# A Mamba mixer stage on one core: broadcast of B as one fp32r matmul, state sum two states behind with three product buffers, next unit's chain moved

## The chip, the cores and the metric

The kernel runs on one NeuronCore of a Trainium2 chip. The metric is the device time of one execution in microseconds (us); the time before is the median of three runs.

## What is computed

The reference is a chain of five stages over 16 samples of 256 tokens with 128 channels: a convolutional token stage, a bidirectional Mamba mixer, an expert-choice layer, an attention layer and a layer of 64 small experts. The change touches the mixer alone. Cut to what matters, it computes for each of two directions (forward, and backward on the flipped sequence):

```python
xz = x @ in_w.T;  xi, z = split(xz)
xi = silu(depthwise_conv4(xi) + conv_b)
dt, B, C = split(xi @ xproj_w.T, [8, 24])        # 8 + 16 + 16 rows
delta = softplus(dt @ dt_w.T + dt_b)
h[t] = exp(delta * A) * h[t-1] + delta * B[t] * xi[t]     # 16 states per channel
y[t] = sum over the 16 states of h[t] * C[t]
out = ((y + xi * D) * silu(z)) @ out_w.T
```

The two outputs are concatenated and go through a fusion matmul; the sum with x is normalised.

## The kernel before

`mixer_stage` cuts the 4096 tokens into 8 tiles of 512 (two samples). A **unit** `u = 2 T + d` is one tile in one direction; there are 16 units. The 256 inner channels lie as 2 x 128 partitions (`CH` = 2), so that most tensors are 128 x 1024. In a unit the 16 states `n` follow one another, and every engine has an order written out by hand per state, in `unit` of its block; a common `drive` calls them. Per state:

- PE `bcast` (L871 to 877) spreads row n of B over 128 partitions into `Bb[n % 2]`, a matmul of fp32 with a column of the 16 x 16 identity `eye` against the first 16 rows of `x40[d]`, the projected rows (16 of B, 16 of C, 8 of dt).
- DVE `to_state` (L1127) makes `dbx` = `du` x `Bb` in PSUM, and `scan` (L1136) the recurrence `hs[n % 4]`.
- ACT `decay` (L1031) makes `dA[d][n % 3]` = exp(`dl` x A), for the state n once scan n - 3 is done.
- POOL `from_state` (L787) multiplies the state by the broadcast row of C: `hc[n % 2]`.
- PE `ysum` (L879 to 885) adds `hc` into `PY` with two fp32 identity matmuls.

PE's own order in state n is: `bcast` of state n + 1, then whatever else belongs to this n, then `ysum` of state n - 1:

```python
if n > 0:
    ysum(u, n - 1)
elif not (isinstance(u, int) and u == 0):
    ysum(u - 1, S - 1)
```

Besides, while unit u runs, the inputs of unit u + 1 are made at states set by four tables (`PE_AT`, `ACT_AT`, `DVE_AT`, `POOL_AT`): PE `conv` in four halves at n = 0, 1, 3, 4; ACT `silu` at 5; PE `xproj` at 5; ACT `x40_copy` at 7; PE `dt` at 6; ACT `softplus` at 8 and `log` at 9; POOL `poly` (three pairs of multiply-add L740 and multiply L744) at 8, 9, 10; DVE `blend` (L1111) at 12; POOL `delta` (L752 `dl`, L755 `du`) at 12; PE `z` at 8 and ACT `silu_z` at 10. The previous unit's output is finished in the first states: DVE `post` (L1145) after scan 1 waits for its last `ysum`, POOL `gate` follows. In every second unit the tail of the previous tile runs too: output matmuls, transposes, the moments (L557, L564), `tail_shift` (L1162) and the scaling on ACT (L1055).

SP writes the C rows of `x40[d]` to DRAM and reads them back spread over the partitions, in four parts of four states.

Of the kernel before, what the change touches and what calls it, by code (L numbers as in the profile page):

```python
# [586 lines left out]
def mixer_stage(nc, a, R, XT, ident, c_dram):  # L587
# [6 lines left out]
    NDA, NHS, NHC = 3, 4, 2  # L594
# [3 lines left out]
    with ExitStack() as ctx:  # L598
# [81 lines left out]
        def _(sp):  # L680
            for dst, src in ((inw[:, :, :], a["inw"]), (mcol[:, :, :, :], a["mcol"]), (alog[:, :, :, :], a["alog"]),
                             (xpw[:, :, :, :], a["xpw"]), (outw[:, :, :], a["outw"]), (fusw[:, :, :], a["fusw"]),
                             (fusb[:, :], a["fusb"]), (gb[:, :, :], a["mix_gb"].partition_broadcast(P)),
                             (eye[:, :], a["eye3"][0:S, 0:S]),
# [5 lines left out]
            def spread(v, d):  # L690
# [19 lines left out]
        def _(pool):  # L710
# [17 lines left out]
            TERMS = ((-0.25, 1.0 / 3), (1.0, -0.5), (1.0, 1.0))  # L728

            def poly(v, i):  # L730

                if i == 0:
                    pool.wait_ge(s["exp_u"], v + 1)
                    if not isinstance(v, int) or v >= 1:
                        pool.wait_ge(s["log1p_done"], v)
                else:
                    pool.wait_ge(s["poly_chain"], 6 * v + 2 * i)
# [41 lines left out]
            def from_state(u, d, n):  # L779
# [1845 lines left out]
```

## Time and profile before

| | |
|---|---|
| three runs | 3718.29, 3719.46, 3722.21 us, median 3719.46 |
| profiled execution, its own time | 3736.96 us |
| its span | 3735.0 us |
| busy, share of the span | PE 89%, DVE 62%, POOL 52%, ACT 46% |
| mean granted TensorE clock | 0.922 of full speed |
| mixer's states, first `dbx` to last `hs` | 744.0 to 1948.0 us |

The profile is of one execution, about 0.5% longer than the median of the runs. Busy shares are over all five stages; the mixer is the third of the span in which the change acts. An fp32 matmul shows as two MATMUL records. Idle time of an engine is given with what ended it.

### The profile page before, as it was taken

Reading aid. Unit: us, or ns where it says so; the run is one execution under the profiler, and the core shown is the slowest. Engines: PE = TensorE matmul, PEld = TensorE weight load, DVE = VectorE, ACT = ScalarE, POOL = GpSimd, SP = SyncE. Lnnn points to the kernel's source line nnn. Section 1 sums busy time; section 2 is a strip of 40 time slices with the busy share of each in tenths; the row PEclk is TensorE's granted clock in tenths of the full one; section 3 lists DMA queues with packets and bytes.
Section 4 is the critical chain, followed back from the end, with each engine's and each line's share of the span. In section 5 each row is a group of like instructions: output and inputs, shape, how many; then the busy total and the mean of one; then the engine's idle time right before and its main releaser. Section 6 shows DMA issues by size and latency. Waiting matters only on the chain. (4 is left out here: it accounts for less than half of the span.)

```text
span 3735.0 us, 42817 instructions
## 1 busy us (share of the span) xinstructions
PE 3309.7 (89%) x12159; PEld 1753.2 (47%) x12159; DVE 2313.9 (62%) x3871; ACT 1709.3 (46%) x2996; POOL 1936.4 (52%) x1477
## 2 busy tenths in 40 slices
PE   8788886399999998999977999979999987999999
PEld 3343433133333333333325655545555655777777
DVE  1688887388878778887872242234444436666665
ACT  0355553245544554455523543434444434555554
POOL 0688885377867778777762000012222224555555
PEclk9899998589979889988887999989999998999999
DMA  1000000111111111111101231100000006545453
GB/s 29 0 9 5 8 4 0 70 46 68 57 46 57 57 57 57 57 53 60 50 18 47 69 59 32 23 26 10 6 9 6 9 7 134 117 109 118 106 116 77
DMA packets 66597, 176.22 MB, mean 47 GB/s; under 512 B 6601, under 2 KB 11337, under 8 KB 57889
## 3 DMA queue, kind: packets, MB, share of 16 engines
q1 hardware_dynamic: 66464, 174.65, 17.3%
q8 instruction: 60, 0.98, 0.1%
q14 instruction: 73, 0.59, 0.1%
HBM read 170.83 MB, written 3.80 MB: 47 GB/s over the span
## 5 line engine op out<-in xcount | busy, mean ns | idle before, releaser
L787 POOL TENSOR_TENSOR hc<-hs,Cs 128x1024 f32<-128x1024 f32 x256 | 616.4, 2414 | 282.1 <-DVE hs L1136 161.7
L884 PE MATMUL PY<-hc,ident 128*128 128x512 f32 x1024 | 582.5, 697 | 86.7 <-POOL hc L787 82.7
L1136 DVE TENSOR_TENSOR_SCAN hs<-dA,dbx 128x1024 f32<-128x1024 f32 x256 | 585.4, 2287 | 27.8 <-ACT dA L1031 4.0
L2248 POOL TENSOR_TENSOR x_sw<-x_s,x_W 128x512 f32<-128x512 f32 x256 | 330.9, 1294 | 298.3 <-ACT x_s L2378 281.5
L1031 ACT ACTIVATE dA<-dl,negA 128x510 f32<-128x510 f32 x512 | 334.6, 710 | 325.8 <-DVE hs L1136 285.6
L1127 DVE TENSOR_TENSOR dbx<-du,Bb 128x1024 f32<-128x1024 f32 x256 | 314.8, 1230 | 163.8 <-PE Bb L876 141.3
L884 PEld LDWEIGHTS PY<-hc,ident 128*128 128x128 f32 x1024 | 203.5, 214 | 422.9 <-issue 259.1
L876 PE MATMUL Bb<-x,eye_s 16*128 16x512 f32 x512 | 321.0, 710 | 9.2 <-DVE dbx L1127 9.2
L2488 DVE TENSOR_TENSOR x_hl<-xhf,x_hh 128x512 fp32r<-128x512 f32 x272 | 187.8, 690 | 201.2 <-ACT x_hh L2385 201.2
L1779 POOL TENSOR_TENSOR mixn<-mix,ri 128x256 f32<-128x256 f32 x128 | 79.0, 617 | 441.5 <-DVE ri L2050 441.5
L2385 ACT ACTIVATE x_hh<-xhf 128x512 fp32r<-128x512 f32 x272 | 162.5, 597 | 289.4 <-DVE xhf L2482 284.5
L1495 ACT ACTIVATE hb<-ePH,e_b 128x512 f32<-128x512 f32 x256 | 175.6, 688 | 235.6 <-PE ePH L1379 234.8
L1390 PE MATMUL ePO<-hb,e_w 128*128 128x512 f32 x512 | 237.3, 592 | 0.0
L1980 ACT ACTIVATE ex<-aPL,nm 128x256 f32<-128x256 f32 x256 | 118.9, 469 | 177.2 <-DVE nm L2044 161.3
L876 PEld LDWEIGHTS Bb<-x,eye_s 16*128 16x128 f32 x512 | 83.0, 201 | 241.5 <-issue 184.6
L265 PE MATMUL PO<-g,w 128*128 128x512 f32 x384 | 186.9, 625 | 3.3 <-ACT g L367 2.4
L2482 DVE TENSOR_TENSOR xhf<-x_sw,xP 128x512 f32<-128x512 f32 x256 | 175.6, 686 | 13.4 <-POOL x_sw L2248 12.3
L256 PE MATMUL PH<-y,w 128*128 128x512 f32 x384 | 177.5, 599 | 0.9 <-ACT y L349 0.9
L367 ACT ACTIVATE g<-PH,b 128x512 f32<-128x512 f32 x192 | 117.9, 685 | 113.7 <-PE PH L256 113.7
L2378 ACT ACTIVATE x_s<-xP 128x512 f32<-128x512 f32 x272 | 161.6, 595 | 1.7 <-PE xP L2295 0.9
L483 DVE SCALAR_TENSOR_TENSOR cv<-HP,dww,cv 128x512 f32<-128x512 f32 x192 | 155.1, 808 | 9.2 <-DVE cv L483 2.1
L1864 PE MATMUL aPA<-mixn,ex 128*128 128x128 f32 x1024 | 139.6, 279 | 23.1 <-DVE aT L2057 21.6
(277 smaller groups left out, 6467.8 us busy)
## 6 DMA issues: line engine op xcount, KB each, us to landing
Cs<-state_out_rows SPq DMA_DIRECT2D x64, 1024.0 KB, 4.7
x_W<-gate_rows SPq DMA_DIRECT2D x128, 512.0 KB, 6.5
wb<-token_weights SPq DMA_DIRECT2D x7, 2048.0 KB, 15.7
araw<-in_x_up SPq DMA_DIRECT2D x16, 272.0 KB, 2.7
w<-in_tok_w SPq DMA_DIRECT2D x16, 192.0 KB, 2.4
x_raw<-in_x_w SPq DMA_DIRECT2D x8, 272.0 KB, 6.7
wb<-in_e_w SPq DMA_DIRECT2D x1, 2048.0 KB, 8.1
e_w<-in_e_w SPq DMA_DIRECT2D x1, 2048.0 KB, 13.5
```

The lines of the kernel that those rows point to most:

```text
L256: mm = nc.tensor.matmul(PH[:, f, :], w1[wi][:, f * P:(f + 1) * P], y[t % 2][:, :], start=True, stop=True)
L265: mm = nc.tensor.matmul(PO[:, :], w2[wi][:, f, :], g[t % 2][:, f, :], start=(f == 0), stop=(f == FC - 1))
L787: nc.gpsimd.tensor_tensor(hc[n % NHC][:, :, :], hs[n % NHS][:, :, :], c_row, ALU.mult).then_inc(s["hc_ready"], 1)
L876: nc.tensor.matmul(Bb[n % 2][:, :], eye[:, n:n + 1].to_broadcast([S, P]), x40[d][0:S, :], start=True, stop=True).then_inc(s["bcast_done"], 1)
L884: nc.tensor.matmul(PY[c][:, :], ident[:, :], hc[n % NHC][:, c, :], start=(n == 0), stop=(n == S - 1)).then_inc(s["y_step"], 1)
L1031: ins = nc.scalar.activation(dst[:, :, lo:lo + L - 1], src[:, :, lo:lo + L - 1], ACT.Exp, scale=negA[:, d, c, n:n + 1])
L1127: nc.vector.tensor_tensor(dbx[:, :, :], du[d][:, :, :], Bb[n % 2][:, :].unsqueeze(1).to_broadcast([P, CH, TOK]), ALU.mult).then_inc(s["dbx ...
L1136: nc.vector.tensor_tensor_scan(order(d, flat(hs[n % NHS])), order(d, flat(dA[d][n % NDA])), order(d, flat(dbx)), 0.0, ALU.mult, ALU.add).t ...
L1390: mm = nc.tensor.matmul(PO[i][:, :], w2[:, e, f, :], hb[i][:, f, :], start=(f == 0), stop=(f == FC - 1))
L1495: nc.scalar.activation(hb[i][:, f, :], PH[:, f, :], ACT.Gelu, bias=b1[:, e, f:f + 1]).then_inc(s["gelu_done"], 1)
L2248: nc.gpsimd.tensor_tensor(sw[c % 2][:, :], s1[c % 2][:, :], W[c // PER % RING][:, c % PER, :], ALU.mult).then_inc(s["weighted"], 1)
L2488: nc.vector.tensor_tensor(hl[c % 2][:, :], hf[c % 2][:, :], hh[c % 2][:, :], ALU.subtract).then_inc(s["hidden_split"], 1)
```

## The change

- `x40` becomes one buffer. Behind its copy ACT makes a second one of the 32 rows of B and C, rounded to fp32r, in `rows[d][0:32]`; DVE's new `low` (after scan 7) writes the remainder of B to `rows[d][32:48]`. The broadcast is now one fp32r matmul of 48 rows (high part, the C rows against zeros of the identity, low part).
- `ysum` runs two states behind (`LAG` = 2) and there are three `hc` buffers (`NHC` = 3), the last state's product in buffer 1 (`buf`).
- The first multiply-add of the polynomial goes from POOL to ACT (at the start of `log`); `silu` on ACT goes from state 5 to 6; POOL's polynomial starts at 7 and is spread over four states; `du` is made one state after `dl`.
- `silu` waits for `post_done` and `du_ready` in place of `yb_ready`; `shift1` goes from state 1 to 2. To make room, `ln` is one buffer and `Wc` takes the place of `outw`.

```diff
-    NDA, NHS, NHC = 3, 4, 2
+    NDA, NHS, NHC, LAG = 3, 4, 3, 2
...
+        eyer = m.sb("eye_r", [BC + S, S], F32R)
+        Wc = outw[:, :, :].rearrange("p d (c e) -> p d c e", c=CH)
...
-        x40 = [m.sb(f"x40_{d}", [XR, TOK]) for d in range(2)]
+        x40 = m.sb("x40", [XR, TOK])
+        rows = [m.sb(f"rows{d}", [BC + S, TOK], F32R) for d in range(2)]
...
-        ACT_AT = {"apply1": 4, "silu": 5, "x40": 7, "softplus": 8, "log": 9, "zs": 10, "apply2": 12, "copy": 13, "store": 15}
-        DVE_AT = {"post": 1, "blend": 12, "stats1": 15, "shift1": 1, "stats2": 6, "shift2": 9}
-        POOL_AT = {"gate": 2, "gain": 3, "root2": 6, "poly": 8, "delta": 12}
+        ACT_AT = {"apply1": 4, "silu": 6, "x40": 7, "softplus": 8, "log": 9, "zs": 10, "apply2": 12, "copy": 13, "store": 15}
+        DVE_AT = {"post": 1, "low": 7, "blend": 12, "stats1": 15, "shift1": 2, "stats2": 6, "shift2": 9}
+        POOL_AT = {"gate": 2, "gain": 3, "root2": 6, "poly": 7, "delta": 12, "du": 13}
...
+        def buf(u, n):
+
+            return n % NHC if n < S - 1 else 1
...
-                if not isinstance(u, int) or step >= NHC:
-                    pool.wait_ge(s["y_step"], CH * (step - NHC + 1))
+                gap = {0: 4, 1: 2, 2: 4, S - 1: 2}.get(n, NHC)
+                if not isinstance(u, int) or u > 0 or n >= NHC:
+                    pool.wait_ge(s["y_step"], CH * (step - gap + 1))
...
-                pe.wait_ge(s["x40_ready"], v + 1)
+                pe.wait_ge(s["high_ready"], v + 1)
...
             def bcast(u, d, n):
                 if n == 0:
-                    pe.wait_ge(s["x40_ready"], u + 1)
+                    pe.wait_ge(s["rows_ready"], u + 1)
                 if not isinstance(u, int) or S * u + n - 1 > 0:
                     pe.wait_ge(s["dbx_ready"], S * u + n - 1)
-                nc.tensor.matmul(Bb[n % 2][:, :], eye[:, n:n + 1].to_broadcast([S, P]), x40[d][0:S, :], start=True, stop=True
+                nc.tensor.matmul(Bb[n % 2][:, :], eyer[:, n:n + 1].to_broadcast([BC + S, P]), rows[d][:, :], start=True, stop=True
...
-                    if n > 0:
-                        ysum(u, n - 1)
+                    if n >= LAG:
+                        ysum(u, n - LAG)
                     elif not (isinstance(u, int) and u == 0):
-                        ysum(u - 1, S - 1)
+                        ysum(u - 1, S + n - LAG)
...
-                    act.wait_ge(s["yb_ready"], v - 1)
+                    act.wait_ge(s["post_done"], v - 1)
+                    act.wait_ge(s["du_ready"], v - 1)
...
-                nc.scalar.activation(x40[d][:, :], PI[0][0:XR, :], ACT.Copy).then_inc(s["x40_ready"], 1)
+                nc.scalar.activation(x40[:, :], PI[0][0:XR, :], ACT.Copy).then_inc(s["x40_ready"], 1)
+                nc.scalar.activation(rows[d][0:BC, :], PI[0][0:BC, :], ACT.Copy).then_inc(s["high_ready"], 1)
...
             def log(v):
                 act.wait_ge(s["exp_u"], v + 1)
+                nc.scalar.activation(pp[:, :, :], eu[:, :, :], ACT.Identity, bias=third[:, 0:1], scale=-0.25
+                                     ).then_inc(s["poly_chain"], 1)
...
+            def low(v, d):
+
+                dve.wait_ge(s["high_ready"], v + 1)
+                nc.vector.tensor_tensor(rows[d][BC:BC + S, :], x40[0:S, :], rows[d][0:S, :], ALU.subtract
+                                        ).then_inc(s["rows_ready"], 1)
```

How the order moves, at two places. First **PE**, states 8 to 12 of the unit u = 4 (names carry buffer numbers); before:

```order
L853 MATMUL PI1<-XT,inw 128x512
L884 MATMUL PY0<-hc1,ident 128x512
L884 MATMUL PY1<-hc1,ident 128x512
L876 MATMUL Bb0<-x40_1,eye_s 128x512
L884 MATMUL PY0<-hc0,ident 128x512
L884 MATMUL PY1<-hc0,ident 128x512
L876 MATMUL Bb1<-x40_1,eye_s 128x512
```

and with the change:

```order
L904 MATMUL PY0<-hc0,ident 128x512
L904 MATMUL PY1<-hc0,ident 128x512
L896 MATMUL Bb0<-rows1,eye_r 128x512
L904 MATMUL PY0<-hc1,ident 128x512
L904 MATMUL PY1<-hc1,ident 128x512
L896 MATMUL Bb1<-rows1,eye_r 128x512
L904 MATMUL PY0<-hc2,ident 128x512
```

The alternation stays; the product summed between two broadcasts is one state older and comes from three buffers in turn.

Second **POOL**, from the last states of one unit's inputs (`dl`, `du`) over a whole unit to the next pair; before:

```order
L752 TENSOR_TENSOR dl<-rv,lw 128x1024
L755 TENSOR_TENSOR du<-dl,xs 128x1024
L787 TENSOR_TENSOR hc<-hs,Cs 128x1024 x9
L740 TENSOR_SCALAR pp<-eu 128x1024
L744 TENSOR_TENSOR pp<-pp,eu 128x1024
L787 TENSOR_TENSOR hc<-hs,Cs 128x1024
L740 TENSOR_SCALAR pp<-pp 128x1024
L744 TENSOR_TENSOR pp<-pp,eu 128x1024
L787 TENSOR_TENSOR hc<-hs,Cs 128x1024
L740 TENSOR_SCALAR pp<-pp 128x1024
L744 TENSOR_TENSOR pp<-pp,eu 128x1024
L787 TENSOR_TENSOR hc<-hs,Cs 128x1024 x2
```

and with the change:

```order
L795 TENSOR_TENSOR hc<-hs,Cs 128x1024 x8
L748 TENSOR_TENSOR pp<-pp,eu 128x1024
L795 TENSOR_TENSOR hc<-hs,Cs 128x1024
L742 TENSOR_SCALAR pp<-pp 128x1024
L795 TENSOR_TENSOR hc<-hs,Cs 128x1024
L748 TENSOR_TENSOR pp<-pp,eu 128x1024
L795 TENSOR_TENSOR hc<-hs,Cs 128x1024
L742 TENSOR_SCALAR pp<-pp 128x1024
L748 TENSOR_TENSOR pp<-pp,eu 128x1024
L795 TENSOR_TENSOR hc<-hs,Cs 128x1024 x2
L755 TENSOR_TENSOR dl<-rv,lw 128x1024
L795 TENSOR_TENSOR hc<-hs,Cs 128x1024
```

Before, three states in a row carry a multiply-add and a multiply each; now one multiply-add is gone and the other five operations are spread over four states, with a product between `dl` and `du`.

## Rows read from the trace of the kernel before

**Rows 1.** Page, costliest groups: count, busy us, mean ns, idle before.

```profile
L787 POOL TENSOR_TENSOR hc<-hs,Cs 128x1024 f32<-128x1024 f32 x256 | 616.4, 2414 | 282.1 <-DVE hs L1136 161.7
```

**Rows 2.** One line each: ns min/median/max, first and last start in us.

```profile
L1127 DVE TENSOR_TENSOR dbx<-du,Bb x256: 1214/1229/1294, 744.0 to 1944.4; 128x1024 f32<-128x1024 f32 x128
...
L1136 DVE TENSOR_TENSOR_SCAN hs<-dA,dbx x256: 2285/2287/2290, 745.4 to 1945.7; 128x1024 f32<-128x1024 f32 x128
```

**Rows 3.** Busy us (x count) PE, PEld, DVE, ACT, POOL; granted clock; DMA share, GB/s.

```profile
745.00:1945.00 1200.00, 1116.43 (x2066) 374.42 (x2066) 988.17 (x682) 601.83 (x847) 908.31 (x439) 0.87 0.14 53
1303.30:1316.90 13.60, 13.60 (x16) 4.22 (x15) 7.93 (x6) 11.13 (x14) 7.84 (x4) 0.51 0.21 87
```

**Rows 4.** Waits, 808 to 1870 us: total us, times, longest.

```profile
DVE dbx L1127 <- PE Bb L876: 128.8, 88, 4.2
POOL hc L787 <- PE PY L884: 109.0, 46, 5.0
...
DVE lw L1111 <- POOL pp L744: 15.2, 9, 2.6
```

**Rows 5.** Timeline, full clock: start, us, what.

```profile
1319.44 1.98 PE L884 MATMUL PY<-hc,ident 128*128 128x512 f32 x4
1321.36 1.12 PE L876 MATMUL Bb<-x,eye_s 16*128 16x512 f32 x2
1322.41 1.98 PE L884 MATMUL PY<-hc,ident 128*128 128x512 f32 x4
```

**Rows 6.** Timeline, half clock.

```profile
1305.30 2.07 PE L876 MATMUL Bb<-x,eye_s 16*128 16x512 f32 x2
...
1311.01 1.22 PE L876 MATMUL Bb<-x,eye_s 16*128 16x512 f32 x1
```

**Rows 7.** Timeline, DVE: plain state, then state with `blend`.

```profile
1326.97 1.23 DVE L1127 TENSOR_TENSOR dbx<-du,Bb 128x1024 f32<-128x1024 f32 x1
...
1330.50 3.28 DVE L1111 COPY_PREDICATED lw<-small,pp 128x1024 f32<-128x1024 int32 x1
1333.67 1.24 DVE L1127 TENSOR_TENSOR dbx<-du,Bb 128x1024 f32<-128x1024 f32 x1
```

**Rows 8.** Timeline, DVE: start of the plain state before; state with `post`.

```profile
1323.26 1.23 DVE L1127 TENSOR_TENSOR dbx<-du,Bb 128x1024 f32<-128x1024 f32 x1
...
1349.94 1.23 DVE L1127 TENSOR_TENSOR dbx<-du,Bb 128x1024 f32<-128x1024 f32 x1
...
1354.86 1.22 DVE L1127 TENSOR_TENSOR dbx<-du,Bb 128x1024 f32<-128x1024 f32 x1
```

**Rows 9.** Timeline, DVE: state with the moments.

```profile
1295.62 1.23 DVE L1127 TENSOR_TENSOR dbx<-du,Bb 128x1024 f32<-128x1024 f32 x1 [0.86 <-PE Bb L876]
...
1300.42 1.23 DVE L1127 TENSOR_TENSOR dbx<-du,Bb 128x1024 f32<-128x1024 f32 x1
```

**Rows 10.** Timeline of the experts stage: fp32r matmuls in a row.

```profile
3401.14 0.39 PE L2295 MATMUL xP<-x_xl,x_up_high 128*128 128x512 f32 x1
3401.37 0.40 PE L2303 MATMUL xP<-x_xh,x_up_high 128*128 128x512 f32 x1
```

**Rows 11.** DVE operations on two SBUF operands: ns min/median/max.

```profile
L2488 DVE TENSOR_TENSOR x_hl<-xhf,x_hh x272: 672/691/695, 3099.7 to 3728.1; 128x512 fp32r<-128x512 f32 x136
...
L1111 DVE COPY_PREDICATED lw<-small,pp x16: 1293/3394/3436, 737.9 to 1862.9; 128x1024 f32<-128x1024 int32 x16
...
L1162 DVE SCALAR_TENSOR_TENSOR mnmr<-mmv,mrs x16: 135/526/1330, 971.4 to 1972.2; 128x4 f32<-128x4 f32 x16
```

**Rows 12.** Timeline, POOL beside the `blend` of rows 7.

```profile
1330.20 5.75 POOL L787 TENSOR_TENSOR hc<-hs,Cs 128x1024 f32<-128x1024 f32 x2
```

**Rows 13.** ACT, ns min/median/max: a function table load, `small`, the `x40` copy.

```profile
L1018 ACT ACT_TABLE_LOAD  x16: 1283/1283/1283, 726.6 to 1839.5; - x16
...
L1019 ACT ACTIVATE small<-eu,edge x16: 1132/1133/1135, 728.8 to 1841.7; 128x1024 f32<-128x1024 f32 x16
...
L1002 ACT ACTIVATE x<-PI x16: 590/590/591, 719.1 to 1829.9; 40x512 f32<-40x512 f32 x16
```

More of the change, by code:

```diff
@@ L634, in mixer_stage @@
         nmr = [m.sb(f"mnmr{i}", [P, SUB]) for i in range(2)]
-        ln = [m.sb(f"mln{i}", [P, SUB, P]) for i in range(2)]
+        ln = m.sb("mln", [P, SUB, P])
         eps = m.sb("meps", [P, SUB])
@@ L726, in _, with poly_add, poly_times @@
             ins.then_inc(s["taps_ready"], 1)
[L728 to L737, printed above, removed]
+            TERMS = (None, (1.0, -0.5), (1.0, 1.0))
+            def poly_add(v, i):
+                pool.wait_ge(s["poly_chain"], 6 * v + 2 * i)
                 apart(pool)
-                x = eu if i == 0 else pp
-                nc.gpsimd.tensor_scalar(pp[:, :, :], x[:, :, :], *TERMS[i], ALU.mult, ALU.add
+                nc.gpsimd.tensor_scalar(pp[:, :, :], pp[:, :, :], *TERMS[i], ALU.mult, ALU.add
                                         ).then_inc(s["poly_chain"], 1)
+            def poly_times(v, i):
                 pool.wait_ge(s["poly_chain"], 6 * v + 2 * i + 1)
@@ L883, in ysum @@
                 for c in range(CH):
-                    nc.tensor.matmul(PY[c][:, :], ident[:, :], hc[n % NHC][:, c, :], start=(n == 0), stop=(n == S - 1)
+                    nc.tensor.matmul(PY[c][:, :], ident[:, :], hc[buf(u, n)][:, c, :], start=(n == 0), stop=(n == S - 1)
                                      ).then_inc(s["y_step"], 1)
@@ L974, in _ @@
             nc.scalar.activation(negA[:, :, :, :], alog[:, :, :, :], ACT.Copy, scale=-1.0).then_inc(s["negA_ready"], 1)
+            nc.scalar.activation(eyer[:, :], eye[:, :], ACT.Copy).then_inc(s["eye_ready"], 1)
             act.wait_ge(s["wc_done"], 1)
[L976 removed]
+            nc.scalar.activation(outw[:, :, :].rearrange("p d e -> p (d e)"), PI[0][:, :], ACT.Copy
                                  ).then_inc(s["wc_ready"], 1)
@@ L1047, in apply @@
                     if not isinstance(T, int) or T >= 1:
-                        act.wait_ge(s["gain_chain"], 3 * T)
+                        act.wait_ge(s["x_turned"], T)
                 else:
                     src = R[:, tile_subs(T), :]
-                    if not isinstance(T, int) or T >= 1:
-                        act.wait_ge(s["x_turned"], T)
                 apart(act)
                 for j in range(SUB):
-                    ins = nc.scalar.activation(ln[i][:, j, :], src[:, j, :], ACT.Identity,
+                    ins = nc.scalar.activation(ln[:, j, :], src[:, j, :], ACT.Identity,
                                                bias=nmr[i][:, j:j + 1], scale=rs[i][:, j:j + 1])
@@ L1165, in prologue @@
             def prologue():
+                low(0, 0)
                 blend(0)
@@ L1183, in unit @@
                             tail_shift(T - 1, 1)
+                    if has_next and n == DVE_AT["low"]:
+                        low(u + 1, 1 - d)
                     if has_next and n == DVE_AT["blend"]:
```

52 lines of the change are left out of this document (35 added, 17 removed).

## Prediction

> **What bounds the kernel now.** I began with the page's groups, cut the mixer out of the span with the line views, and then read how its cycle of states is paced. The states run from 744.0 to 1945.7 + 2.3 = 1948.0 us [rows 2]: 1204 us for 256 states in 16 units. POOL's product is the largest group but idles 282 us before it [rows 1], so POOL is not full. In the same stretch PE is busy 1116 of 1200 us, DVE 988, POOL 908, ACT 602, and the granted clock is 0.87 of full [rows 3]. With only two levels, 1.2 and 2.4 GHz, a mean of 0.87 means that about a quarter of the stretch ran at 1.2. DVE's largest wait is on PE's broadcast of B (129 us), POOL waits 109 us for PE to free a product buffer, and the blend waits 15 us for POOL's polynomial [rows 4]. So the recurrence on DVE would set the pace, and PE, in order and at times at half clock, holds it up.
>
> DVE's own pace in a plain state is 1326.97 - 1323.26 = 3.71 us [rows 7, 8]. PE's plain state, one broadcast and one sum, takes 1322.41 - 1319.44 = 2.97 us at full clock [rows 5], but 1311.01 - 1305.30 = 5.71 us at half [rows 6], and one extra group of PE (half a conv pair, projection, dt, z) adds another 1.9 or 3.7 us, since it is as many matmuls as a sum.
>
> **DVE's floor before.** 256 plain states: 256 x 3.71 = 950 us. A state with `post` takes 1354.86 - 1349.94 = 4.92 us [rows 8], 1.2 more; 15 times, 18 us. A state with the blend takes 1333.67 - 1326.97 = 6.70 us [rows 7], 3.0 more; 15 times, 45 us. The moments take 1300.42 - 1295.62 = 4.80 us in place of 3.71 [rows 9], 1.1 more, twice per tile in 7 tiles, 15 us; the shift (median 0.53 us [rows 11]) 14 times, 7 us. Together 1035 us. The stage lasts 1204, so **169 us are stalls** of DVE, 10.6 a unit. These are what the change can win.
>
> **The broadcast as fp32r.** An fp32r matmul of 512 columns follows the last after 3401.37 - 3401.14 = 0.23 us at full clock [rows 10]; the fp32 pair of the broadcast occupies PE for about 1.05 us with its start [rows 5]. The rows of the experts have 128 rows in the array and this one 48, so I bound the new broadcast by 0.23 (nothing but the stream) and 0.45 us (with the start that the fp32 one shows, some 0.2). I take 0.4: a plain state on PE falls from 2.97 to 2.3 us at full clock and from 5.7 to 4.4 at half. A unit has 16 of them: 10 us less work for PE at full clock. At half clock PE is still slower than DVE, but by 0.7 us a state and no longer by 2.0.
>
> **Sum two behind, three products.** It costs no instruction. A broadcast now stands behind a sum whose product is a state older, so PE can be some 5 us late before DVE sees it: `Bb` for state n + 2 is asked for when `dbx` n is done and needed a scan, a `dbx` and a scan later. POOL's 109 us of waits for a buffer go; they were on the path only through the broadcasts behind them.
>
> **POOL's chain.** One multiply-add less, and the other five operations over four states. Before, POOL fell behind by three states' work at the blend; now each polynomial state carries at most a multiply and once a multiply-add as well. I expect the blend's 15 us of waits to be gone. The extra work on ACT, an activation of 1.1 us like `small` and a copy of 0.6 [rows 13], falls where ACT is already busy 11.1 of 13.6 us [rows 3]. Laid out by hand from scan 3: silu one state later, two table loads of 1.3 us around it, the projection, both copies, dt, softplus, log: decay 11 comes about 0.8 us after DVE wants it. I charge 0.8 us a unit, 15 times, **12 us**; bounds 0 (the chain is early enough) and 5 (both matmul groups of the chain at half clock).
>
> **`low` on DVE.** New on the very engine that is to set the pace, 15 times in the stretch. The nearest row is the same operation, a subtraction of two SBUF operands to fp32r with 512 elements a partition: 0.69 us, never above 0.70, also where POOL was running [rows 11]. I take 0.7 x 15 = **10.5 us**. The other bound is the blend: 1.29 us in the prologue, when POOL is idle, 3.4 us in the other 15 units [rows 11], and in [rows 7, 12] it ends about 1.3 us after the POOL product that it had found running (1332.5), while POOL's next product takes 3.4 us for 2.35. The shift too takes 0.14 us or up to 1.33. If `low` does that, it starts behind scan 7 together with the product that the same scan releases, waits for its 2.35 us, and costs 3.0.
> The Trainium skill (SBUF — State Buffer, Who interferes with whom) says that a Vector instruction with two SBUF inputs and a GpSimd instruction reading SBUF exclude each other for a whole instruction, whoever starts first. The blend and the shift agree with it (3.4 against 1.29 us), the subtraction of the experts does not (0.69 us always). By it `low` would cost 3.0; I keep the nearest row and make the other a rival.
>
> **Edges of a unit.** The last sum of a unit now comes in PE's state 1, behind a second broadcast and a second conv half, and `post` still asks for it after scan 1. At full clock it is ready about 0.3 us before. If the clock is low there (PE idles at the blend just before), a conv half and a sum cost 1.9 us more each, 3.8 together; I take that for half of the units, 1.9 us each. For a projection and a dt that fall into a slow stretch I add 0.8. Together 2.7 x 15 = **40 us** of stalls that stay, bounds 0 and 8 a unit. Prologue: one more copy, 1 us.
>
> **Sum.** 1035 + 10.5 + 12 + 40 + 1 = 1099 us for the 1204 of now: **105 us less**. Against the profiled execution's 3737 that is 3632; against the median of the runs (17.5 less than the profiled one), **3614 us**. The other four stages are untouched.
>
> **Rivals.** The measurement can tell 0.2% (7.4 us) from no change.
>
> 1. *`low` is held by POOL's product.* +2.3 us a unit, 34.5 us, of which the 12 us for ACT's lateness go again, since DVE is then later than the chain: net 22 more, **3637**. For it: blend and shift. Against: the experts' subtraction. Chance 0.22.
> 2. *The chain of the next unit is late in every unit.* Projection and dt at half clock (3.8 us) and ACT near full: 5.5 us a unit in place of the 1.6 charged, 3.9 x 15 = 59 more, **3673**. For it: ACT's 82% in that stretch and dt behind a second copy. Chance 0.14.
> 3. *No stalls are left.* The lag takes them all in: 52 us less, **3562**. For it: PE would have 10 us less work in every unit. Chance 0.12.
> 4. *The clock stays down: slower than before.* Place: the plain states 9 to 15, where PE at full clock would work 2.3 of 3.71 us. In 1303 to 1317 the clock was at half (0.51) though PE was recorded busy throughout [rows 3], so busy records alone do not hold it up, and idling can only make it worse. PE's work in a unit at full clock is about 16 x 2.3 + 7 x 1.9 + 3 (tail) = 53 us; it meets the 75 us (1204 / 16) of today when 42% of the time is at half clock, and beyond that PE is the bound and the kernel slower. At 50% a unit takes 80 us: 16 x 4.5 = 72 more than now, **3791**. Against it: at half clock PE works 4.4 us per state and so without pause, and today's slow stretches end in such work. Chance 0.05.
>    The Trainium skill (TensorE: Matmul & The Clock Gate, What's actually happening) calls the low clock the default which activity releases; by that rule taking work from PE speaks against this change. The trace's quarter at half clock, with PE recorded 93% busy, is at least no argument against it.
> 5. *It does nothing:* PE's waits were not on the path, **3719**. Against it the 129 us of DVE's waits [rows 4]. Chance 0.03.
>
> The forecast itself, 3590 to 3630, has 0.44. **Range:** from 3570, nearly at the case without stalls, to 3675, which takes in the held `low` and the late chain; it leaves out the slower case, the null and most of rival 3. Faster by over 0.2%: 0.44 + 0.22 + 0.14 + 0.12 = 0.92; within 0.2% 0.03; slower 0.05.
>
> **What the profile after would show.** `dbx`'s first start to the last scan's end near 1099 us, the clock mean over the mixer above 0.87; DVE's wait on `Bb` at a quarter of 129 us or less, POOL's wait on PE for a buffer nearly gone; the broadcast one MATMUL record a state, the next sum within 0.45 us of it; `low` at 0.7 us (or up to 3.0, rival 1); waits of `post` on PE, some 2 us a unit. A wait of scans on `dA` in states 10 and 11 is rival 2; a clock mean under 0.8 is rival 4. I am wrong if DVE's plain state isn't 3.71 us or if most of the 169 us stays with all these waits gone.

## The result and the profile after

| | before | after |
|---|---|---|
| median (range) of four runs each | 3720.84 us (3718.29 to 3729.4) | 3573.93 us (3567.46 to 3590.24) |
| profiled execution, its span | 3736.96, 3735.0 us | 3568.95, 3567.2 us |
| first `dbx` to the end of the last `hs` | 1203.9 us (744.0 to 1948.0) | 1050.2 us (724.7 to 1774.9) |
| of that at half clock | 303 us | 151 us |

The ratio is 0.9595, 95% interval 0.9558 to 0.9633: 147 us less, where 105 were forecast. The stage of states alone lost 153.7 us. Below, every comparison of parts goes by this stage, because what runs ahead of the mixer, which no edit touches, ends at different times in different executions: the first `dbx` stands at 744.0 before, at 724.7 after, and between 723.8 (e11) and 756.8 us (e6) over all the kernels here. That is more than several of the edits are worth. The stage has a weakness of its own: each kernel was profiled once, so it comes from one execution, and nothing here says how far it varies. The table of all runs therefore gives both differences, of the stage and of the medians. What lies behind the last scan took 1787 us before and 1792 after.

In the views below `bcast` is L896, `ysum` L904, `dbx` L1160, the scan L1169, `low` L1137, `blend` L1144, `dl` and `du` L755 and L762, POOL's polynomial L742 (multiply-add) and L748 (multiply), `post` L1178. The page's group of POOL's product, as [rows 1]: count, busy us, mean ns, idle before it.

```profile
L795 POOL TENSOR_TENSOR hc<-hs,Cs 128x1024 f32<-128x1024 f32 x256 | 623.8, 2443 | 142.8 <-DVE hs L1169 135.3
```

The idle time in front of it is halved, and nearly all of it is now waiting for a scan. The two operations of DVE's recurrence, as [rows 2] (ns min/median/max, first and last start), have kept their durations:

```profile
L1160 DVE TENSOR_TENSOR dbx<-du,Bb x256: 1203/1229/1302, 724.7 to 1771.3; 128x1024 f32<-128x1024 f32 x128
```

```profile
L1169 DVE TENSOR_TENSOR_SCAN hs<-dA,dbx x256: 2285/2286/2290, 726.0 to 1772.6; 128x1024 f32<-128x1024 f32 x128
```

The whole stage in one window, as [rows 3] (busy us and count of PE, PEld, DVE, ACT, POOL; granted clock, DMA share, GB/s):

```profile
724.70:1774.90 1050.20, 890.63 (x1815) 330.22 (x1816) 989.44 (x698) 624.67 (x879) 899.98 (x424) 0.93 0.17 61
```

DVE works 989 of 1050 us, as many as before in 1204; PE lost 227 us of work, some of it because the same matmuls ran at the higher of its two clocks. Waits from 790 to 1700 us (total us, times, longest), as [rows 4]; that is 13.7 units, where the 808 to 1870 us of [rows 4] are 13.9:

```profile
PE PY L904 <- DVE yb L1178: 30.0, 14, 3.1
...
DVE hs L1169 <- ACT dA L1060: 10.0, 20, 1.4
...
POOL hc L795 <- PE PY L904: 6.1, 4, 1.7
...
DVE dbx L1160 <- PE Bb L896: 4.8, 10, 0.6
...
DVE yb L1178 <- PE PY L904: 1.0, 4, 0.4
```

DVE's wait for the broadcast fell from 128.8 to 4.8 us, POOL's for a product buffer from 109.0 to 6.1, and the blend's for POOL's polynomial is gone. `post` (`yb`) hardly waits, 1.0 us in all: PE waits for `post`, 30.0 us. The plain state of DVE, and the broadcast on PE with what follows it, as [rows 7, 5]:

```profile
1139.48 1.23 DVE L1160 TENSOR_TENSOR dbx<-du,Bb 128x1024 f32<-128x1024 f32 x1
1140.80 2.29 DVE L1169 TENSOR_TENSOR_SCAN hs<-dA,dbx 128x1024 f32<-128x1024 f32 x1
1143.19 1.23 DVE L1160 TENSOR_TENSOR dbx<-du,Bb 128x1024 f32<-128x1024 f32 x1
1144.51 2.29 DVE L1169 TENSOR_TENSOR_SCAN hs<-dA,dbx 128x1024 f32<-128x1024 f32 x1
1146.83 0.68 DVE L1137 TENSOR_TENSOR rows<-x,rows 16x512 fp32r<-16x512 f32 x1
1147.44 1.21 DVE L1160 TENSOR_TENSOR dbx<-du,Bb 128x1024 f32<-128x1024 f32 x1
```

```profile
1201.39 0.50 PE L896 MATMUL Bb<-rows,eye_r 48*128 48x512 f32 x1
1201.83 1.97 PE L864 MATMUL PI<-XT,m_cw 128*128 x4
```

3.71 us from `dbx` to `dbx` stands, `low` adds 1147.44 - 1143.19 - 3.71 = 0.54, and the broadcast takes 1201.83 - 1201.39 = 0.44 us. The two operations of DVE that the prediction priced by [rows 11], in ns min/median/max:

```profile
L1137 DVE TENSOR_TENSOR rows<-x,rows x16: 681/681/682, 700.6 to 1678.8; 16x512 fp32r<-16x512 f32 x16
```

```profile
L1144 DVE COPY_PREDICATED lw<-small,pp x16: 1293/3328/3440, 718.5 to 1698.0; 128x1024 f32<-128x1024 int32 x16
```

Where the time of a unit goes by state is a reading of its own: the distance from one `dbx` to the next, as the mean over units 2 to 14, in us. `post` stands in state 1, the blend in 12, in every second unit the moments in 6 and 15, and `low` in 7.

| kernel | state 1 | state 12 | state 15 | the other 13 | a unit | stage |
|---|---|---|---|---|---|---|
| before | 5.98 | 7.91 | 6.12 | 56.3 | 76.3 | 1203.9 |
| after | 5.03 | 6.66 | 4.33 | 50.2 | 66.3 | 1050.2 |

### The profile page after: what moved, and what is told of

Read it like the earlier page. It is cut to its first block and busy times, and to the rows that moved or that the text cites. A ratio compares the mean times of both kernels' runs of the same rounds, so it can differ in the third digit from the quotient of the medians.

```text
span 3567.2 us, 42354 instructions
## 1 busy us (share of the span) xinstructions
PE 3063.6 (86%) x11903; PEld 1700.7 (48%) x11903; DVE 2313.6 (65%) x3887; ACT 1732.1 (49%) x3029; POOL 1925.1 (54%) x1462
## 5 line engine op out<-in xcount | busy, mean ns | idle before, releaser
L795 POOL TENSOR_TENSOR hc<-hs,Cs 128x1024 f32<-128x1024 f32 x256 | 623.8, 2443 | 142.8 <-DVE hs L1169 135.3
L904 PE MATMUL PY<-hc,ident 128*128 128x512 f32 x1024 | 548.2, 661 | 136.3 <-POOL hc L795 102.9
L1169 DVE TENSOR_TENSOR_SCAN hs<-dA,dbx 128x1024 f32<-128x1024 f32 x256 | 585.3, 2286 | 33.1 <-ACT dA L1060 10.0
L904 PEld LDWEIGHTS PY<-hc,ident 128*128 128x128 f32 x1024 | 194.3, 204 | 384.1 <-issue 241.1
L1160 DVE TENSOR_TENSOR dbx<-du,Bb 128x1024 f32<-128x1024 f32 x256 | 314.3, 1228 | 28.1 <-POOL du L762 4.9
L896 PEld LDWEIGHTS Bb<-rows,eye_r 48*128 48x128 f32 x256 | 48.4, 189 | 238.5 <-issue 135.0
L1900 PEld LDWEIGHTS aPA<-mixn,ex 128*128 128x128 f32 x1024 | 129.1, 191 | 64.3 <-issue 56.8
## 6 DMA issues: line engine op xcount, KB each, us to landing
wb<-token_weights SPq DMA_DIRECT2D x7, 2048.0 KB, 15.3
```

Source lines behind the costliest of these rows:

```text
L795: nc.gpsimd.tensor_tensor(hc[buf(u, n)][:, :, :], hs[n % NHS][:, :, :], c_row, ALU.mult).then_inc(s["hc_ready"], 1)
L904: nc.tensor.matmul(PY[c][:, :], ident[:, :], hc[buf(u, n)][:, c, :], start=(n == 0), stop=(n == S - 1)).then_inc(s["y_step"], 1)
L1160: nc.vector.tensor_tensor(dbx[:, :, :], du[d][:, :, :], Bb[n % 2][:, :].unsqueeze(1).to_broadcast([P, CH, TOK]), ALU.mult).then_inc(s["dbx ...
L1169: nc.vector.tensor_tensor_scan(order(d, flat(hs[n % NHS])), order(d, flat(dA[d][n % NDA])), order(d, flat(dbx)), 0.0, ALU.mult, ALU.add).t ...
L1900: mm = nc.tensor.matmul(PA[:, t, :, n, :], ex[g % 2][:, n, t * P:(t + 1) * P], mx[g % 2][:, n, :], start=True, stop=True)
```

## The experiments

The theory at this point: the stalls of [rows 3, 4] were the price, all three parts took some of them away, and the fp32r broadcast, which halves PE's plain state, took most. The rival: POOL, 2 to 6 us late at the blend, set as much of it. The first four kernels undo one part, or all but one.

**e1: the broadcast back in fp32**, the 48 rows kept.

```diff
-        eyer = m.sb("eye_r", [BC + S, S], F32R)
+        eyer = m.sb("eye_r", [BC + S, S])
-        rows = [m.sb(f"rows{d}", [BC + S, TOK], F32R) for d in range(2)]
+        rows = [m.sb(f"rows{d}", [BC + S, TOK]) for d in range(2)]
```

> The changed kernel with rows and the identity in fp32, so the broadcast is an fp32 pair again (48 rows), all else as changed; the low part is zero but still made. Changed kernel: 3574 us, mixer from first dbx to last scan 1050 us. Theory A (PE's work was the limit; the fp32r broadcast carries the gain): 0.6 us more PE work a state at full clock, some 10 us a unit, PE near 64 us a unit against DVE's 65: stage 1120 to 1160, total 3640 to 3680, granted clock over the mixer back under 0.90. Theory B (the slack of lag and third buffer carries it): stage at most 1075, total at most 3600. Theory C (POOL's chain carries it): as B, under 1065.

Measured: 3585.12 us, ratio 0.9677 (0.9605 to 0.9749), stage 1068.9: only 19 us are lost, 11 by the medians. Theory A, mine, is out; B's bound of 1075 holds. DVE's wait for the broadcast is 17.3 us in place of 4.8, and that for `dA` 16.4 in place of 10.0. One window of this kernel, columns as above:

```profile
728.00:1773.00 1045.00, 996.38 (x2032) 344.35 (x2033) 961.88 (x685) 615.92 (x864) 885.43 (x418) 0.96 0.17 61
```

and the same stretch of the changed kernel:

```profile
728.00:1773.00 1045.00, 887.36 (x1810) 328.44 (x1809) 984.35 (x697) 623.36 (x876) 899.37 (x424) 0.93 0.17 61
```

With 109 us more work, PE is granted a higher clock: 83 us of the stage at half clock in place of 151. The single matmul saves PE 0.6 us a state, 0.6 x 256 = 154 us of the stage by estimate, but PE's busy time over the stage falls by 123 only, from 1013.5 to 890.6: the rest, if the estimate holds, is what the lower clock takes.

**e2: the sum one behind, two buffers.**

```diff
-    NDA, NHS, NHC, LAG = 3, 4, 3, 2
+    NDA, NHS, NHC, LAG = 3, 4, 2, 1
-            return n % NHC if n < S - 1 else 1
+            return n % NHC
-                gap = {0: 4, 1: 2, 2: 4, S - 1: 2}.get(n, NHC)
+                gap = NHC
```

> The changed kernel with the sum one state behind and two product buffers, all else as changed. Theory A: PE has room enough, stage 1065 to 1090, total 3590 to 3615. Theory B: POOL waits for buffers again and the broadcast waits behind the sum: stage over 1110, total over 3635. Theory C: stage about 1060, since the chain no longer makes POOL late.

Measured: 3586.72 us, ratio 0.9663 (0.9602 to 0.9725), stage 1053.5: 3 us, or 13 by the medians, neither clear of noise; the total can't tell this kernel from e1. Of the three theories only C's 1060 comes near. POOL waits for a buffer 15.3 us instead of 6.1. So the 109 us of [rows 4] did not need the third buffer to go; they were PE's lateness, which the other two parts remove.

**e3: the chain as before.** `silu` at 5, the first multiply-add on POOL, three pairs at 8, 9, 10, `du` directly behind `dl`; `low` and the fp32r rows stay.

```diff
-"silu": 6, ... "poly": 7, "delta": 12, "du": 13
+"silu": 5, ... "poly": 8, "delta": 12, "du": 12
-            TERMS = (None, (1.0, -0.5), (1.0, 1.0))
+            TERMS = ((-0.25, 1.0 / 3), (1.0, -0.5), (1.0, 1.0))
...
-                nc.scalar.activation(pp[:, :, :], eu[:, :, :], ACT.Identity, bias=third[:, 0:1], scale=-0.25
-                                     ).then_inc(s["poly_chain"], 1)
```

> The changed kernel with silu at state 5, the first multiply-add on POOL, the polynomial at states 8 to 10 and du right behind dl, all else as changed. Theory A or B: the lag takes POOL's lateness in, stage 1060 to 1080, total 3585 to 3605, with blend waiting some 1 to 2 us a unit for the polynomial. Theory C: stage over 1100, total over 3625.

Measured: 3651.53 us, ratio 0.9845 (0.9788 to 0.9902), stage 1126.8: 77 us are lost (78 by the medians), half of the whole gain, as theory C had it. The waits of this kernel, 790 to 1700 us:

```profile
POOL hc L801 <- PE PY L903: 55.9, 21, 6.1
DVE lw L1141 <- POOL pp L754: 35.6, 12, 3.1
DVE yb L1175 <- PE PY L903: 33.4, 10, 5.4
...
DVE dbx L1157 <- PE Bb L895: 1.0, 3, 0.4
```

The broadcast is on time everywhere. What is late is POOL: the blend waits for the polynomial in 12 of 12 units, and `post` for the last sums, whose products POOL made late. State 12 takes 9.86 us in place of 6.66, state 1 7.52 in place of 5.03.

**e4: only the fp32r broadcast** (with `low`), that is e2's and e3's edits together.

```diff
-    NDA, NHS, NHC, LAG = 3, 4, 3, 2
+    NDA, NHS, NHC, LAG = 3, 4, 2, 1
-"silu": 6, ... "poly": 7, "delta": 12, "du": 13
+"silu": 5, ... "poly": 8, "delta": 12, "du": 12
...
```

> Only the fp32r broadcast (with its copy and low), sum and chain as before. Theory A: most of the gain of 154 us of the stage stays, stage 1080 to 1120 where before had 1204. Theory B or C: less than half of it, stage over 1125. If the parts only add, stage = 1050 + what e2 and e3 lose.

Measured: 3666.99 us, ratio 0.9855 (0.9797 to 0.9914), stage 1125.9, as long as e3: with the chain undone, the lag is worth nothing in the stage (the medians lie 15 us apart, the ratios nearly together). It is also near 1050 + 3 + 77 = 1130, where the losses of e2 and e3 just add. The broadcast alone takes 78 of the 154 us, most of it out of DVE's wait for it:

```profile
DVE dbx L1157 <- PE Bb L895: 44.3, 36, 2.9
```

**e5: only the lag** and three buffers, in the kernel before (with `Wc` in `outw` to make room).

```diff
-    NDA, NHS, NHC = 3, 4, 2
+    NDA, NHS, NHC, LAG = 3, 4, 3, 2
...
-                    if n > 0:
-                        ysum(u, n - 1)
+                    if n >= LAG:
+                        ysum(u, n - LAG)
...
-                        ysum(u - 1, S - 1)
+                        ysum(u - 1, S + n - LAG)
```

> The kernel before with only the sum two behind and three product buffers. Known: before 1204 us of stage, changed 1050; the sum undone in the changed kernel costs 3 us, the chain undone 77, the fp32r broadcast undone 19, sum and chain undone together 76. If the lag is of no use where the chain makes POOL late: stage 1190 to 1204. If its use was only hidden by the fp32r broadcast (both take up PE's lateness): stage 1130 to 1175, total 3645 to 3690.

Measured: 3688.09 us, ratio 0.9921 (0.9887 to 0.9954), stage 1171.8: 32 us, the second case. Its waits from 790 to 1700 us, 12.3 units:

```profile
DVE yb L1151 <- PE PY L889: 59.1, 12, 7.6
...
DVE lw L1117 <- POOL pp L748: 37.0, 13, 3.1
...
DVE dbx L1133 <- PE Bb L881: 11.7, 15, 1.8
```

Of 129 us of waits for the broadcast all but 11.7 are gone, but most of that comes back in two other places: `post` now waits for the sums (state 1: 10.31 us for 5.98), and the blend for POOL (37.0 us for 15.2; state 12: 9.80 us for 7.91). The two states together are 6.2 us a unit longer, some 93 us in 15 units. POOL was nearly as late before: its product of state 11 ended 7.4 us after the scan of that state on average, here 8.8. DVE, held up by PE in states 5 to 11, was just later still.

**e6: only the chain**, e1's and e2's edits together.

```diff
-    NDA, NHS, NHC, LAG = 3, 4, 3, 2
+    NDA, NHS, NHC, LAG = 3, 4, 2, 1
-        eyer = m.sb("eye_r", [BC + S, S], F32R)
+        eyer = m.sb("eye_r", [BC + S, S])
...
```

> The changed kernel with the fp32 broadcast and the sum one behind with two buffers: the chain alone (low stays). If the chain alone is the cure (theory C): stage 1069 to 1090. If broadcast and lag stand in for each other in taking up PE's lateness, as the small prices of each alone suggest: stage 1100 to 1150, total 3625 to 3675.

Measured: 3626.95 us, ratio 0.9726 (0.9665 to 0.9787), stage 1106.9, the second case. The chain alone, with `low` and the 48 rows, gives 97 us, more than either other part alone. Its clock is high (103 us at half), and DVE still waits 42.2 us for the broadcast.

Which part of the chain is it? The next four undo one move each; the two behind them, e8 and e9, try to gain more.

**e7: the polynomial late.** The first multiply-add stays on ACT; the other operations stand at 8, 9 and 10 as before.

```diff
-"poly": 7
+"poly": 8
-                    if has_next and n == POOL_AT["poly"] + 1:
-                        poly_add(u + 1, 1)
...
+                    if has_next and n in (POOL_AT["poly"] + 1, POOL_AT["poly"] + 2):
+                        poly_add(u + 1, n - POOL_AT["poly"])
+                        poly_times(u + 1, n - POOL_AT["poly"])
```

> The changed kernel with the polynomial one state later and dense: multiply at state 8, multiply-add and multiply at 9 and at 10; the first multiply-add stays on ACT. Which part of the chain carries its 77 us: if it is when the polynomial ends, blend waits for it as with the chain undone and the stage loses 30 to 60 us; if it is the multiply-add taken from POOL or du moved a state, it loses less than 15.

Measured: 3590.66 us, ratio 0.9631 (0.9569 to 0.9693), stage 1079.2: 29 us, one short of the first case. State 12 has 20 of them, (7.99 - 6.66) x 15. This profile fell on an execution with a low clock, 0.931, where two of the four had 0.939 and 0.941 and were 10 us shorter; by the medians the loss is 17. The blend waits again:

```profile
DVE lw L1140 <- POOL pp L748: 14.3, 13, 1.7
```

**e10: the first multiply-add back on POOL**, in state 7.

```diff
-            TERMS = (None, (1.0, -0.5), (1.0, 1.0))
+            TERMS = ((-0.25, 1.0 / 3), (1.0, -0.5), (1.0, 1.0))
...
+                        poly_add(u + 1, 0)
                         poly_times(u + 1, 0)
```

> The changed kernel with only the first multiply-add back on POOL (at state 7, before the multiply). Chain as a whole 77 us, polynomial late 29 us. If POOL's room is what counts: 1.05 us a unit more on POOL before the blend, stage 1060 to 1080. If only the order counts: 1050 to 1056.

Measured: 3589.1 us, ratio 0.9617 (0.955 to 0.9684), stage 1063.2: 13 us, so POOL's room counts, again as a wait of the blend:

```profile
DVE lw L1148 <- POOL pp L754: 13.7, 14, 1.4
```

**e11: `silu` back at state 5.**

```diff
-"silu": 6
+"silu": 5
```

> The changed kernel with silu back at state 5. If silu's place carries the rest of the chain's 77 us (29 are the polynomial's place): stage over 1075. If it is there for ACT's waits only: 1046 to 1056, with the dA waits of states 10 and 11 (10 us) smaller, since ACT's burst starts a state earlier.

Measured: 3568.66 us, ratio 0.957 (0.9503 to 0.9636), stage 1047.0, 3 us less than the change. The move of `silu` brought nothing (the waits for `dA` are 8.6 us for 10.0); this version is the fastest of all, by less than the runs can tell.

**e12: `du` directly behind `dl`.**

```diff
-"delta": 12, "du": 13
+"delta": 12, "du": 12
```

> The change with one number undone: du stands directly behind dl in POOL's state 12, ahead of the product of that state (POOL_AT du 12). The arithmetic is the same. Theory (most of what the chain gives is POOL being free and on time when the blend comes; the place of du is one product's worth of POOL time): POOL's product of state 12 begins 2 to 3 us later and is summed later, but two sums of lag absorb that; du is ready a state earlier and no one needed it. The stage stays between 1048 and 1060 us (1050.2 in the changed kernel), the total between 3565 and 3585. Rival (the place of du is what the rest of the 77 us of the chain rests on: undoing the polynomial's place alone gave 29 and the first multiply-add alone 13, so 35 would be left for it): POOL's product falls behind by a whole product, PE's last sums and post wait, the stage is 1075 to 1090, with the loss at states 15, 0 and 1 as waits of post on PY.

Measured: 3603.3 us, ratio 0.9688 (0.9663 to 0.9713), stage 1088.9. My theory gave it 10 us at most; the rival held, with its loss where it put it: 39 us (29 by the medians), and the state that grew is state 1, 8.04 us for 5.03. (The product that `du` is put ahead of is that of state 13, not 12 as I wrote.) The waits show it:

```profile
POOL hc L795 <- PE PY L904: 72.0, 29, 5.8
...
DVE yb L1178 <- PE PY L904: 40.5, 14, 5.1
```

How a single product's delay gets there is seen in the timeline of unit 6 (start, us, what, idle before). POOL of the changed kernel:

```profile
1171.54 2.35 POOL L755 TENSOR_TENSOR dl<-rv,lw 128x1024 f32<-128x1024 f32 x1
1173.85 2.35 POOL L795 TENSOR_TENSOR hc<-hs,Cs 128x1024 f32<-128x1024 f32 x1
1176.16 2.35 POOL L762 TENSOR_TENSOR du<-dl,xs 128x1024 f32<-128x1024 f32 x1
1178.48 4.66 POOL L795 TENSOR_TENSOR hc<-hs,Cs 128x1024 f32<-128x1024 f32 x2
```

POOL and then PE of e12, the same states:

```profile
1196.08 2.35 POOL L755 TENSOR_TENSOR dl<-rv,lw 128x1024 f32<-128x1024 f32 x1
1198.50 2.35 POOL L762 TENSOR_TENSOR du<-dl,xs 128x1024 f32<-128x1024 f32 x1
1200.82 4.65 POOL L795 TENSOR_TENSOR hc<-hs,Cs 128x1024 f32<-128x1024 f32 x2
1206.93 2.35 POOL L795 TENSOR_TENSOR hc<-hs,Cs 128x1024 f32<-128x1024 f32 x1 [1.46 <-PE PY L904]
```

```profile
1199.12 0.50 PE L896 MATMUL Bb<-rows,eye_r 48*128 48x512 f32 x1
1203.22 3.63 PE L904 MATMUL PY<-hc,ident 128*128 128x512 f32 x4 [3.60 <-POOL hc L795]
1206.78 0.50 PE L896 MATMUL Bb<-rows,eye_r 48*128 48x512 f32 x1
```

With `du` ahead of it, the product of state 13 starts 2.4 us later behind `dl`. PE stands 3.60 us for it, and the sum that follows runs at half clock (3.63 us for 1.98). The product of state 15 goes into buffer 1 and needs that sum, so POOL in its turn waits for PE (1.46 us), and so on to the last sum, for which `post` waits. Two sums of lag do not absorb this: PE takes its work in order, and the third buffer is not in turn at the end of a unit. Nor would less lag help: e3 and e4 have this order on POOL too and differ in the lag alone. With two sums (e3) state 1 takes 7.52 us and state 15 4.33; with one (e4) 5.12 and 6.04, where DVE waits 1.7 us a unit for the first broadcast of the next unit. The lag moves the state at which POOL's lateness is paid.

**e8: POOL waits for the blend** before the product that otherwise runs beside it.

```diff
                         poly_times(u + 1, 2)
+                        pool.wait_ge(s["log1p_done"], u + 2)
```

> The changed kernel, with POOL waiting for the blend before the product of state 11. In the changed kernel the blend finds this product running in every unit and takes 2.8 to 3.4 us where it takes 1.29 with POOL idle. If the two exclude each other while one runs: blend 1.3 us, 1.5 to 2 us a unit less on DVE, stage 1020 to 1028, total 3543 to 3555; POOL loses nothing, since its next product now takes 3.4 us for 2.35. If the blend's time is its own or the wait moves to POOL's lateness: stage 1045 to 1060.

Measured: 3574.02 us, ratio 0.9582 (0.9521 to 0.9643), stage 1054.6, the second case. The blend in this kernel, and the waits that came for it:

```profile
L1145 DVE COPY_PREDICATED lw<-small,pp x16: 1293/1344/1368, 729.4 to 1715.3; 128x1024 f32<-128x1024 int32 x16
```

```profile
POOL hc L795 <- PE PY L905: 28.4, 18, 3.5
...
POOL hc L795 <- DVE lw L1145: 25.4, 13, 2.3
...
DVE yb L1179 <- PE PY L905: 23.8, 14, 4.1
```

The blend alone takes 1.34 us: the other 2 us of it were POOL's product. State 12 fell by 1.83 us, but POOL is 1.95 us later behind it, and state 1 grew by 1.50 and state 15 by 0.44, by the waits above the same road as in e12. Nothing is gained.

**e9: e8 with `post` one state later,** to give the late sums room.

```diff
-        DVE_AT = {"post": 1,
+        DVE_AT = {"post": 2,
...
+                        pool.wait_ge(s["log1p_done"], u + 2)
```

> Blend first as in e8 (stage 1055 us, blend 1.3 us), and the unit's output one state later, after scan 2. In e8 DVE got 1.5 to 2 us a unit at the blend and lost them at state 1, waiting for the last sum of the unit before, since POOL was later. If that wait is all that took the gain: gone with a state's more slack (3.7 us), stage 1020 to 1032, total 3543 to 3557. If POOL's lateness itself bounds the unit: the loss appears elsewhere (du, buffers), stage over 1045.

Measured: 3592.23 us, ratio 0.9658 (0.9574 to 0.9743), stage 1073.3, again the second case. States 1 and 12 are at 3.81 and 4.75 us, `post` itself now standing in state 2, but the states other than 1, 12 and 15 lost 4.3 us a unit: `post` holds `PY`, PE waits for it, and broadcasts and sums behind come late.

```profile
POOL hc L795 <- PE PY L905: 47.7, 30, 3.5
PE PY L905 <- DVE yb L1179: 45.1, 14, 4.3
...
DVE dbx L1161 <- PE Bb L897: 29.7, 40, 2.7
```

All of them by the same measure (steps in us as above; `stage` and half clock of the one profiled execution, the medians of four to ten runs). The runs were made in five rounds, and the kernel before had medians of 3714.41 to 3726.71 us in them, so 12 us between two medians can be the round:

| kernel | state 1 | state 12 | other 14 | stage | stage against after | median against after | half clock |
|---|---|---|---|---|---|---|---|
| e1 broadcast in fp32 | 5.14 | 6.23 | 56.1 | 1068.9 | +19 | +11 | 83 |
| e2 sum as before | 4.94 | 6.19 | 55.3 | 1053.5 | +3 | +13 | 147 |
| e3 chain as before | 7.52 | 9.86 | 53.9 | 1126.8 | +77 | +78 | 213 |
| e4 only fp32r | 5.12 | 8.65 | 57.1 | 1125.9 | +76 | +93 | 257 |
| e5 only the lag | 10.31 | 9.80 | 54.0 | 1171.8 | +122 | +114 | 247 |
| e6 only the chain | 5.57 | 6.17 | 58.0 | 1106.9 | +57 | +53 | 103 |
| e7 polynomial late | 4.98 | 7.99 | 55.1 | 1079.2 | +29 | +17 | 205 |
| e8 blend first | 6.53 | 4.83 | 55.1 | 1054.6 | +4 | 0 | 185 |
| e9 with `post` at 2 | 3.81 | 4.75 | 59.3 | 1073.3 | +23 | +18 | 239 |
| e10 multiply-add on POOL | 4.93 | 7.89 | 54.2 | 1063.2 | +13 | +15 | 142 |
| e11 `silu` at 5 | 4.98 | 6.67 | 54.4 | 1047.0 | -3 | -5 | 137 |
| e12 `du` behind `dl` | 8.04 | 6.66 | 54.4 | 1088.9 | +39 | +29 | 179 |

Three parts undone one at a time cost 19 + 3 + 77 = 99 us; each alone gives 78 + 32 + 97 = 207; together they give 154. By the medians it is 102, 181 and 147, the same order. So the parts stand in for one another. Inside the chain the four moves sum to 29 + 13 + 39 - 3 = 78 by the stage, against 77 for all of them, but to 17 + 15 + 29 - 5 = 56 against 78 by the medians: that they simply add is not shown. The ratios have intervals of 0.0025 to 0.0085 to either side, 9 to 31 us, so the totals alone separate e3 to e6, and e12 by a little, from the changed kernel; the smaller losses rest on the states and waits of one profile each.

The small moves of the change (what `silu` waits for, `shift1` in state 2, one `ln` buffer, `Wc` in `outw`) stay in all kernels but e5, which has only the last of them, and none was undone alone.

## Why the prediction was right or wrong

The median lies in the range and on the side that was forecast, but outside the likeliest case's own 3590 to 3630. It is 4 us inside the range's end at 3570, and two of the four runs lie beyond that end: that it is inside is luck. The stage measured 1050.2 us where the sum gave 1099: what happened has the size of rival 3, no stalls left, whose stage is 1099 - 52 = 1047. It does not have that rival's reason, that the lag takes the stalls in: without the lag the stage is 1053.5 (e2). By the steps:

- **What bounds the kernel.** Right: DVE's recurrence, 3.71 us a state, was the floor. The changed kernel stands near it, 1035 + 8 for `low`, so 7 us are left by subtraction. The waits come to more, 4.8 + 10.0 us from 790 to 1700, so the floor of 1035 was some 10 us high; the terms behind it that I can name are the blend, 6.66 - 3.71 = 2.95 on average for 3.0 taken, and `low`, 0.54 for 0.7. The shift, charged with 7 us, took 3.3 in all, 14 times. The rest of the 10 us I have not traced.
- **The broadcast as fp32r.** Right in size, 0.44 us for 0.4 taken. Its worth was not stated alone; it is 19 us in the finished kernel and 78 by itself.
- **Sum two behind.** The waits went as forecast, 109.0 to 6.1 us, but not by this part: without it they are 15.3 (e2). What it takes from the broadcast it mostly moves to `post` and the blend (e5).
- **POOL's chain.** "I expect the blend's 15 us of waits to be gone" was right as an event and wrong as a price. The undone chain costs 77 us. [Rows 4] show a wait in a kernel where DVE itself was late. POOL's states 8 to 10 carried a product, a multiply and a multiply-add, 2.35 + 2.35 + 1.04 = 5.74 us, in a step of 3.71: 6 us behind after three of them, and only 1.36 us of slack ahead. That sum could have been made before: it gives a blend that waits as soon as DVE keeps its pace, 3 us a unit in e3. I moved `du` at no cost and for no gain; that is worth 39 us (29 by the medians), the largest single move of the chain.
- **The chain on ACT.** 12 us charged; 10.0 measured in the scans' waits for `dA`, from 790 to 1700 us. Right in size, though most of it in units 5, 7, 9, 11 and 13 (state 11: 5.04 us there, 3.71 in the others from 1 to 14), where I had it in all.
- **`low`.** 10.5 us charged, 0.54 x 15 = 8 measured; rival 1, with 3.0 us each, fell. The size is right by luck, since the row that it came from is another case. I called the experts' subtraction an operation on two SBUF operands, but its `xhf` is a PSUM tensor (`m.ps` in kernel.py), and `low` reads two tensors in SBUF. So that row says nothing against rival 1. What kept `low` short is that it starts before the product; more on it below.
- **Edges of a unit, 40 us.** This is the step that failed: its place was right, its condition did not come. It rested on half of the units having their last sums at half clock and `post` waiting for them. `post` waited 1.0 us in all from 790 to 1700; PE was done before it and waited for it, 30.0 us. The charge took the slow stretches of the profile before as given. They shrank with the stalls, from 303 to 151 us, and they are no longer at the edge: over units 2 to 14 the mean granted clock in states 0 and 1 is 1.00 and 0.98, where it was 0.82 and 0.93 before. With `du` moved the last products reach PE in time. e12 shows the edge that I had in mind: the clock is 0.68 in states 15 and 0, and state 1 takes 8.04 us, a loss of 39 us in the stage, though from POOL's lateness and not from the clock alone.
- **Rivals 2, 4 and 5** fell: dA's waits are as small as charged, the clock rose from 0.87 to 0.93, and the gain is no null. Rival 4 had a true part, below. Its break-even was misnamed: 53 us of work that take 75 mean that 42% of the work is done at half clock, which is 59% of the time; the stage had 14% of its time there.
- **From the stage to the total.** The stage was 49 us shorter than in the sum, the median only 40 shorter than forecast. The forecast took the profiled execution as 17.5 us above the median, as it was before; after, it was 5 below, the first `dbx` stood 19 us earlier and what lies behind the last scan took 5 longer. That these nearly cancel is chance.

## What to carry to other kernels

A wait measured on one engine is the difference of two latenesses, so a small one next to a large one (the blend's 15 us beside the broadcast's 129) may be a second bound that the first hides. Add up the work of every engine state by state against the pace at which the faster kernel would run: POOL's 5.74 us in a step of 3.71 was to be seen before. And where an engine that is off the critical path works just in time, the place of one operation between two others (here `du`) can be worth as much as a new kind of matmul (39 us of the stage against 19 for the broadcast).

Two sums of lag and a third buffer were worth 3 us of the stage (13 by the medians, neither clear of noise) once the work was spread: a longer queue is what is left to try after the load of each step is even, not before.

## What the runs showed of the hardware that was not expected

- **The clock and the work of TensorE.** In the same stretch of 1045 us the kernel with the fp32 pair (e1) had PE recorded busy 996 us at a mean granted clock of 0.96, and the one with the single fp32r matmul 887 us at 0.93; over the stage 83 and 151 us were at half clock, 1.2 GHz for 2.4. All four runs of each agree: 0.948 to 0.949 over the whole program against 0.935 to 0.940. The fp32 pair in the kernel with one sum of lag does the same, 103 us at half (e6) against 147 (e2). The Trainium skill (TensorE: Matmul & The Clock Gate, What's actually happening) calls the low clock the default, which activity releases; this pair agrees with it. So part of the work that the fp32r broadcast takes from PE is paid back, which is what rival 4 feared, only far short of its break-even; that it cost the stage anything is not shown. The amount of work is not the whole of it: the kernel before had as many matmul records as e1 (2066 in 1200 us, 2032 in 1045) and a clock of 0.87. What it had besides were stalls, of PE for POOL and for DVE; that they are the cause is not shown.
- **Who waits when DVE and POOL meet.** The blend takes 1.29 to 1.37 us when POOL is made to wait (e8) and a median of 3.33 beside a product that it found running. `low` took 681 or 682 ns in all 16 units; it starts with scan 7's end, 0.05 to 0.13 us ahead of the product that the same scan releases in each of the 15 units, and the product is the longer one, 2.76 to 2.86 us there for 2.35 in the state behind. In unit 6:

```profile
1143.25 2.36 POOL L795 TENSOR_TENSOR hc<-hs,Cs 128x1024 f32<-128x1024 f32 x1 [1.36 <-DVE hs L1169]
1146.96 2.78 POOL L795 TENSOR_TENSOR hc<-hs,Cs 128x1024 f32<-128x1024 f32 x1 [1.35 <-DVE hs L1169]
```

  `low` started at 1146.83, 0.13 us ahead, and the product takes 2.78 us for 2.36. The Trainium skill (SBUF — State Buffer, Who interferes with whom) says that the order of issue decides who blocks; both cases here agree. Rival 1 had the rule right and the order wrong: it took the product to be first.
- **An operand in PSUM.** The experts' subtraction [rows 11] reads `xhf` in PSUM and one tensor in SBUF. In the profile before, nine of its 272 start while POOL's product `x_sw`, of two SBUF tensors, has 0.85 to 1.23 us still to run, and they take 0.68 to 0.69 us like the others. One of them:

```profile
3133.13 1.46 POOL L2248 TENSOR_TENSOR x_sw<-x_s,x_W 128x512 f32<-128x512 f32 x1 [0.75 <-ACT x_s L2378]
3133.36 0.68 DVE L2488 TENSOR_TENSOR x_hl<-xhf,x_hh 128x512 fp32r<-128x512 f32 x1
```

  POOL was first here, and DVE was not held, unlike the blend, whose operands are all in SBUF.

What stays open: which activity of PE the clock follows; how far the stage varies from one execution to the next; what the small moves of the change are worth; the other half of the overlap of the parts (207 alone against 154 together), of which only the blend's and `post`'s waits in e5 are shown; and whether a kernel can have both e8's short blend and the products of the last states on time: that was not tried beyond e9.
